# A macaron block on eight cores: five idle matmuls in place of twenty ahead of the first weight product, and none in place of nineteen behind the first logits

## The chip, the cores and the metric

The kernel runs on all eight cores of one Trainium2 chip (trn2, two dies of four cores). Each core computes one of the eight sequences of the batch, with the same program and the same weights; no core speaks to another. The metric is the device time in microseconds of the slowest core of an execution, and of several executions the median.

## The reference, cut to what matters

Three residual steps on x, an array of 8 x 2048 x 512 in fp32: half a tree network, a gated linear recurrence along the tokens, half a tree network again (the same weights as the first). Each works on a layer norm of x.

```
def tree(x, Wq, routers, leaf_values, Wout_w, Wout_b):       # 512 wide, 255 routers, 256 leaves
    gate = sigmoid((x @ Wq.T) @ routers.T)
    leaf_prob = product of gate or 1 - gate along each path, 8 levels
    return (leaf_prob @ leaf_values) @ Wout_w.T + Wout_b

def recurrence(x, Wa, Wx, ba, bx, Lam):
    r, i = sigmoid(x @ Wa + ba), sigmoid(x @ Wx + bx)
    at = sigmoid(Lam) * exp(-r * log(8))
    bt = sqrt(1 - at * at) * (i * x)
    return y with y[t] = at[t] * y[t - 1] + bt[t]

x = x + 0.5 * tree(layernorm(x), ...)
x = x + recurrence(layernorm(x), ...)
x = x + 0.5 * tree(layernorm(x), ...)
```

## The kernel before, in words

A core holds its 2048 tokens as 16 tiles of 128 in SBUF and works on them in five groups of 2, 4, 4, 4 and 2 tiles (SIZES). Each group passes through the first tree (logits1, leaves1, ffn1), the recurrence (rows2, gates, y) and the second tree (logits3, leaves3, ffn3), the groups staggered, so that one group's matmuls run beside another group's vector work. Every fp32 product is made of three fp16 products of high and low parts (helper `products`, L1093 and L1099), the parts scaled by powers of two that are found on the chip from the weights' largest values.

The engines' programs are written out by hand, each in its own order; on TensorE it is the order of the calls at the end of its block and then the table ORDER. Before the first group stand the weights' own products. `keep_busy` (L1028) issues matmuls of the 128 x 128 identity with itself in fp32 into a scratch bank of PSUM, which nothing reads; each appears in the trace as two matmul instructions. The start on TensorE is, in order:

- a one-column matmul (L1020), then `keep_busy(WARM_UP)`;
- `w1_products` (L1041): Wq times the routers in fp32, 16 matmuls of 256 columns, seen as 32. It waits for the routers and for the first half of Wq, and before its second half for the second half of Wq; SyncE's queue loads the routers (L268), Wq's first half (L270), the first group's x (L272), Wq's second half (L270), and then leaf values, the output weight and the rest;
- `first_rows` (L1111), transposes of the first group's normalised rows, which GpSimd makes (L357);
- `w2_products` (L1075, L1079): the leaf values times the output weight, in four pieces, with the transpose of the first product's largest values (`peak_rows`, L1053) and the spreading of its scale (`spread_scales`, L1060) between them;
- `first_logits` (L1125, L1127, L1131) and the spreading of the second scale (L1060), then `keep_busy(KEEP_WARM)`;
- `leaves1` of the first group (L1167), transposes of the leaf probabilities, which VectorE makes on its way through the tree (L719, L722, L727); `ffn1` of the first group (L1093 and L1099 on w2h and leaf1h), which also waits for the low part of the second weight (VectorE, L865); then `peaks` (L1053 and L1060), the largest values and the scale of the gate weights. Behind that scale stand VectorE's `set_scale` (L843 to L859) and ScalarE's splitting of the gate weights (L425), and behind these the second group's rows, logits and the first gates.

The two counts stand in one line, and are used in two calls:

```
WARM_UP, KEEP_WARM = 20, 19
...
def keep_busy(count):
    for _ in range(count):
        nc.tensor.matmul(psum[:, SCRATCH_BANK, 0:P], ident[:, :], ident[:, :], start=True, stop=True)

keep_busy(WARM_UP)
...
first_logits()
keep_busy(KEEP_WARM)
```

Of the kernel before, what the change touches and what calls it, by code (L numbers as in the profile page):

```python
# [30 lines left out]
def macaron_kernel(nc, x_in, w_a, w_x, columns, w_q, routers, leaf_values, w_out, b_out, out):  # L31
# [25 lines left out]
    ROOT = 2.0 ** 7  # L57
    HIDDEN_SCALE = ROOT * 2.0 ** (DEPTH - 1)
    TOP = 14
    WARM_UP, KEEP_WARM = 20, 19  # L60
    EXPONENT = 0x7F800000

    ROOT_SCALE = (0.5 / XN) ** 2
# [1218 lines left out]
def build_program(nc, shapes):  # L1282
    args = [nc.dram_tensor(f"in_{name}", shape, mybir.dt.float32, kind="ExternalInput").ap()
            for name, shape in shapes]
    args.append(nc.dram_tensor("out_x", shapes[0][1], mybir.dt.float32, kind="ExternalOutput").ap())
    macaron_kernel(nc, *args)
# [41 lines left out]
```

How the kernel before makes its waits and increments, by code:

```python
        def wait(eng, semaphore, count):  # L201
            if count > 0:
                eng.wait_ge(semaphore, count)
# [61 lines left out]
        @block.sync  # L266
# [14 lines left out]
            def move_squares(n, g):  # L281
                if g is None or g in DIRECT[n]:
                    return
                sp.wait_ge(squared_up[n], squared_tiles(n, g))
                if n == 2:
                    wait(sp, scaled, KD * (g - 1))
                source = as_squares(squares_b if n == 2 else squares, g)
                to = as_squares(columns_of(n, g), g)
                for q in range(QUADS):
                    sp.dma_start(to[:, q, :, :], source[q * SQ:(q + 1) * SQ, :, :, :]).then_inc(moved[n], 16)
# [1 line left out]
            def store(g):  # L295
                n = 1 if g == LAST else 2
                for t in range(FIRST[g], FIRST[g + 1], n):
                    sp.wait_ge(added3, t + n)
                    sp.dma_start(out_t[:, t:t + n, :], resid[:, t:t + n, :]).then_inc(stored, 16)
# [7 lines left out]
            def step(s, a, b, c, d, n, n2):  # L308
                move_squares(2, a)
                move_squares(3, c)
                if n2 is not None:
                    load(n2 + 1)
                    move_squares(1, n2)
                if d is not None:
                    store(d)
            steps(step)
            sp.wait_ge(stored, 16 * ((ALL_TILES - SIZES[LAST]) // 2 + SIZES[LAST]))
# [24 lines left out]
            def normalise_rows(n, g, tiles):  # L343
                pool.wait_ge(row_scale[n], 3 * g + 3)
                if n == 2 and g and g - 1 not in DIRECT[n]:
```

## Time and profile before

| what | us |
| --- | --- |
| median of three runs | 283.6 |
| lowest and highest run | 283.02, 285.72 |
| the profiled execution | 286.64 |
| span of its slowest core (core 6) | 284.4 |
| median span of cores 0 to 3, clock 0.957 | 275.6 |
| median span of cores 4 to 7, clock 0.863 | 283.5 |

A span goes from a core's first to its last instruction; the execution's own time holds 2.2 us more than the slowest span. Times in the trace count from the start of each core's span. The granted clock is the share of full speed (2.4 GHz) that TensorE was allowed; in the profiled execution cores 4 to 7 were granted 0.81 from about 14.5 to 175 us, and cores 0 to 3 were not.
TensorE has a matmul in flight for 254.0 us of core 6's span, VectorE is busy for 213.8, ScalarE for 146.9 and GpSimd for 123.8. The engine that is busiest over the whole span isn't the bound of every stretch; the chain of waits, below, tells which engine each stretch hangs on.

### The profile page before, as it was taken

The page shows a single profiled execution, that of the slowest core. Times are in us where ns is not written, and L with a number is a line of the kernel's source. Part 1 is how long each engine was busy: PE and PEld are TensorE (multiplying, and loading weights), DVE is VectorE, ACT ScalarE, POOL GpSimd, SP SyncE. Part 2 cuts the span into 40 slices and gives each one's busy share as a digit, 9 for nine tenths or more (in the row PEclk, how much of TensorE's full clock was granted, in tenths as well). Part 3 has the DMA queues.
Part 4 walks back from the last instruction along what each step waited for, and adds up shares of the span by engine and source line. Part 5 has one row for each costly group of instructions (what it writes and reads, how often), then busy time and mean ns, then how long its engine had stood idle before and what let it go on. Part 6 is the DMA issues. An engine that isn't in the chain of part 4 may idle for free.

```text
span 284.4 us, 4009 instructions; the slowest of 8 cores (272.5 to 284.4 us)
## 1 busy us (share of the span) xinstructions
PE 254.0 (89%) x1396; PEld 159.7 (56%) x1396; DVE 213.8 (75%) x476; ACT 146.9 (52%) x243; POOL 123.8 (44%) x149
## 2 busy tenths in 40 slices
PE   5999887896998899999999999998999688849595
PEld 5973574773587344755444844446656576548362
DVE  2227595999694999594399978996989966984945
ACT  6011264675072836426876428968287499802310
POOL 1060260468064813907589315658055365524300
PEclk9988888887688688888888888999999999968889
DMA  6999500000007123060330330530305600001115
GB/s 120 309 336 312 181 0 0 2 0 1 2 0 154 71 48 100 0 144 6 74 74 2 50 100 2 117 104 2 74 0 106 192 1 1 2 0 74 39 37 221
DMA packets 11205, 21.75 MB, mean 76 GB/s; under 512 B 1073, under 2 KB 3121, under 8 KB 10930
## 3 DMA queue, kind: packets, MB, share of 16 engines
q1 hardware_dynamic: 11040, 21.50, 27.5%
q8 instruction: 11, 0.18, 0.3%
q14 instruction: 8, 0.07, 0.1%
q10 hardware_dynamic: 146, 0.01, 0.0%
HBM read 9.44 MB, written 4.19 MB: 48 GB/s over the span
## 4 chain that ended last, share of the span: by engine, by line
PE 56%; DVE 25%; ACT 8%; issue 4%; POOL 3%; DMA 2%; SPq 1%; ACTq 0%; DVEq 0%; POOLq 0%
PE psum L1093 28%; PE psum L1099 14%; DVE prob L722 7%; PE psum L1075 3%; DVE state L789 3%; PE psum L1041 3%; PE psum L1028 3%; POOL n3l L368 3%; PE psum L1214 2%; DMA norm<-squares 2%; DVE leaf L722 2%; DVE state L781 2%; PE psum L1167 2%; DVE squares L821 2%; DVE wal L865 1%
## 5 line engine op out<-in xcount | busy, mean ns | idle before, releaser
L357 POOL TENSOR_SCALAR norm<-resid,neg_mean,rstd 128x512 f32<-128x512 f32 x48 | 50.0, 1076 | 1.6
L335 POOL TENSOR_SCALAR var_eps<-moments 128x4 f32<-128x4 f32 (+1 forms) x15 | 3.7, 244 | 88.3 <-DVE moments L678 87.8
L673 DVE BATCH_NORM_STATS2 stats<-resid 128x6 f32<-128x512 f32 x48 | 30.9, 678 | 8.3 <-DMA resid<-in_x 8.3
L1093 PE MATMUL psum<-n2h,wah 128*128 128x512 f16 (+1 forms) x80 | 28.3, 371 | 2.4 <-ACT n2h L486 1.8
L477 ACT ACTIVATE gate<-psum,scales 128x512 f32<-128x512 f32 x16 | 10.6, 683 | 37.8 <-PE psum L1099 34.8
L1093 PE MATMUL psum<-n2h,wxh 128*128 128x512 f16 (+1 forms) x80 | 28.5, 369 | 0.0
L1093 PE MATMUL psum<-n2h,wxl 128*128 128x512 f16 (+1 forms) x80 | 28.5, 369 | 0.0
L1093 PE MATMUL psum<-n2h,wal 128*128 128x512 f16 (+1 forms) x80 | 28.3, 371 | 0.0
L722 DVE SCALAR_TENSOR_TENSOR prob<-gate,prob 128x8 f32<-128x8 f32 (+5 forms) x100 | 26.2, 303 | 1.7
L368 POOL TENSOR_TENSOR n2l<-cols,n2h 128x512 f16<-128x512 f32 (+1 forms) x20 | 19.7, 1012 | 16.7 <-ACT n2h L486 11.9
L789 DVE TENSOR_TENSOR_SCAN state<-decay,carry,state 128x512 f32<-128x512 f32 (+1 forms) x16 | 21.7, 1415 | 0.0
L437 ACT ACTIVATE tanh_r<-psum,columns_s,scales 128x512 f32<-128x512 f32 (+1 forms) x20 | 13.7, 687 | 14.5 <-PE psum L1099 14.5
L1099 PE MATMUL psum<-n2l,wah 128*128 128x512 f16 (+1 forms) x80 | 20.9, 366 | 0.0
L1099 PE MATMUL psum<-n2l,wxh 128*128 128x512 f16 (+1 forms) x80 | 20.9, 363 | 0.0
L368 POOL TENSOR_TENSOR n3l<-norm,n3h 128x512 f16<-128x512 f32 (+1 forms) x12 | 15.1, 1289 | 11.4 <-ACT n3h L486 11.3
L467 ACT ACTIVATE tanh_i<-psum,columns_s,scales 128x512 f32<-128x512 f32 (+1 forms) x20 | 13.6, 689 | 12.1 <-PE psum L1099 11.6
L1093 PE MATMUL psum<-w1h,n3h 128*128 128x256 f16 x64 | 17.8, 309 | 0.4 <-ACT tanh_r L437 0.4
L1093 PE MATMUL psum<-w1l,n3h 128*128 128x256 f16 x64 | 17.7, 307 | 0.0
L1093 PE MATMUL psum<-w2h,leaf1h 128*128 128x512 f16 x36 | 15.8, 439 | 1.6 <-ACT leaf1h L431 0.9
L771 DVE SCALAR_TENSOR_TENSOR cols<-tanh_i,cols 128x512 f32<-128x512 f32 (+1 forms) x20 | 12.1, 621 | 6.6 <-ACT tanh_i L467 6.6
L719 DVE TENSOR_SCALAR prob<-gate 128x4 f32<-128x4 f32 (+1 forms) x20 | 3.0, 206 | 17.2 <-ACT gate L477 17.1
L1214 PE MATMUL psum<-ident,state 128*128 128x128 f32 x64 | 9.3, 305 | 7.3 <-DVE state L789 7.3
(145 smaller groups left out, 607.5 us busy)
## 6 DMA issues: line engine op xcount, KB each, us to landing
out_x<-resid SPq DMA_DIRECT2D x7, 512.0 KB, 3.0
resid<-in_x SPq DMA_DIRECT2D x3, 1024.0 KB, 20.8
cols<-squares_b SPq DMA_DIRECT2D x12, 256.0 KB, 4.7
norm<-squares SPq DMA_DIRECT2D x12, 256.0 KB, 4.6
norm<-in_w_q SPq DMA_DIRECT2D x2, 512.0 KB, 9.8
resid<-in_x SPq DMA_DIRECT2D x2, 512.0 KB, 7.7
norm<-in_w_out SPq DMA_DIRECT2D x2, 512.0 KB, 12.0
state<-in_w_x SPq DMA_DIRECT2D x1, 1024.0 KB, 17.7
```

Of the source, the lines that this page charges most:

```text
L357: nc.gpsimd.tensor_scalar(to, of, neg_mean[n][:, at:at + 1], rstd[n][:, at:at + 1], ALU.add, ALU.mult).then_inc(normed[n], 1)
L368: nc.gpsimd.tensor_tensor(split_view(nl[n][:, k, :], g), by_token(columns_of(n, g), g, k), split_view(nh[n][:, k, :], g), ALU.subtract).th ...
L437: nc.scalar.activation(tanh_r[c % 2][:, tokens(g)], psum[:, gate_bank(g, c, 0), tokens(g)], ACT.Tanh, bias=ba_half[:, c:c + 1], scale=act_ ...
L467: nc.scalar.activation(tanh_i[c % 2][:, tokens(g)].rearrange("p (q t j) -> p t q j", q=QUADS, t=SIZES[g]), split_view(psum[:, gate_bank(g, ...
L477: nc.scalar.activation(gates[:, 2 * j:2 * j + 2, :].rearrange("p t n -> p (t n)"), psum[:, banks[j], :], ACT.Tanh, scale=act_scale[:, W_1: ...
L673: nc.vector.bn_stats(stats[n][:, at, :], resid[:, at, :]).then_inc(stat[n], 1)
L722: nc.vector.scalar_tensor_tensor(under[:, :, :, side], t, sign_of, probs[:, 0:size, n:2 * n], ALU.add, ALU.mult)\
L771: nc.vector.scalar_tensor_tensor(cols, tanh_i[c % 2][:, tokens(g)].rearrange("p (q n) -> p q n", q=QUADS), 1.0, cols, ALU.add, ALU.mult).t ...
L789: nc.vector.tensor_tensor_scan(state[:, c, tokens(g)], decay[:, c, tokens(g)], state[:, c, tokens(g)], carry[:, c:c + 1] if g else 0.0, AL ...
L1093: nc.tensor.matmul(o, *pairs_[q], start=(q == 0), stop=False)
L1099: last = nc.tensor.matmul(o, *pairs_[q], start=False, stop=stop)
L1214: last = nc.tensor.transpose(psum[:, BANKS["y", g][t], c * P:c * P + P], state[:, c, t * P:t * P + P], ident[:, :])
```

## The change

The two counts are lowered: five matmuls of the identity in place of twenty between the one-column matmul and `w1_products`, and none in place of nineteen between `first_logits` with its scale and `leaves1`.

```diff
@@ -57,7 +57,7 @@
     ROOT = 2.0 ** 7
     HIDDEN_SCALE = ROOT * 2.0 ** (DEPTH - 1)
     TOP = 14
-    WARM_UP, KEEP_WARM = 20, 19
+    WARM_UP, KEEP_WARM = 5, 0
     EXPONENT = 0x7F800000
 
     ROOT_SCALE = (0.5 / XN) ** 2
```

On TensorE, at the start of the program (the row of L1028 is `keep_busy`, that of L1041 `w1_products`, that of L1111 `first_rows`; a row counts matmuls, of which the trace shows two instructions each where they are in fp32):

```order
 L1007 UNCONDITIONAL_BRANCH
 L1020 MATMUL psum<-one,sign_row 128x1
-L1028 MATMUL psum<-ident 128x128 x20
+L1028 MATMUL psum<-ident 128x128 x5
 L1041 MATMUL psum<-root,norm 128x256 x16
 L1111 MATMUL psum<-ident,norm 128x128 x8
```

Nothing changes its place; fifteen matmuls are gone from one row. On TensorE again, from the last of the first group's logits (L1131) over the scale of the second weight (L1060) to the leaf transposes (L1167) and the first matmul of ffn1 (L1093):

```order
 L1131 MATMUL psum<-w1l,n1h 128x256 x4
 L1060 MATMUL psum<-scale_rows,ones_row 128x3
-L1028 MATMUL psum<-ident 128x128 x19
 L1167 MATMUL psum<-ident,leaf 128x128 x4
 L1093 MATMUL psum<-w2h,leaf1h 128x512
```

The row of nineteen is gone and its neighbours now stand next to each other. The other four engines issue the same instructions in the same order as before.

## Rows read from the trace of the kernel before

**Rows 1.** Spans and mean granted TensorE clock, by core and die.

```profile
core 1: 278.5 us, clock 0.951
...
core 3: 278.2 us, clock 0.945
...
die 0 (median of its cores): 275.6 us, clock 0.957
die 1 (median of its cores): 283.5 us, clock 0.863
```

**Rows 2.** Chain that ended last, core 6: start us, us, what, with its count.

```profile
10.91 7.51 PE psum L1041 x32
...
25.74 4.43 PE psum L1075 x8
...
40.62 1.21 DVE w2l L865
41.88 1.23 PE psum L1093 x4
```

**Rows 3.** PE's timeline, core 6: start us, us, operation, [idle before it, releaser].

```profile
3.40 7.51 PE L1028 MATMUL psum<-ident 128*128 128x128 f32 x40
...
34.69 5.35 PE L1028 MATMUL psum<-ident 128*128 128x128 f32 x38
40.31 0.92 PE L1167 MATMUL psum<-ident,leaf 128*128 128x128 f32 x4 [0.27 <-DVE leaf L722]
...
45.03 0.44 PE L1053 MATMUL psum<-ident,peak 128*1 128x128 f32 x2
```

**Rows 4.** VectorE's timeline of core 6 behind ffn1.

```profile
45.50 0.41 DVE L843 TENSOR_REDUCE peak_row<-psum 1x2 f32<-1x256 f32 x1 [3.02 <-PE psum L1053]
```

**Rows 5.** Wq's two halves (L270), core 6: issues, and from issue to landing.

```profile
L270 SPq DMA_DIRECT2D norm<-in_w_q x2: 467/530/593, 1.5 to 2.6; - x2
...
DMA to landing us min/median/max: 8.9/9.8/10.8
```

**Rows 6.** PE's timeline of core 0.

```profile
3.40 6.41 PE L1028 MATMUL psum<-ident 128*128 128x128 f32 x40
10.65 7.14 PE L1041 MATMUL psum<-root,norm 128*128 128x256 f32 x32 [0.83 <-DMA norm<-in_w_q]
...
32.55 4.51 PE L1028 MATMUL psum<-ident 128*128 128x128 f32 x38
38.25 0.87 PE L1167 MATMUL psum<-ident,leaf 128*128 128x128 f32 x4 [1.19 <-DVE leaf L722]
39.81 0.39 PE L1093 MATMUL psum<-w2h,leaf1h 128*128 128x512 f16 x1 [0.70 <-DVE w2l L865]
...
42.41 0.38 PE L1053 MATMUL psum<-ident,peak 128*1 128x128 f32 x2
```

**Rows 7.** PE's timeline of core 1.

```profile
3.41 7.68 PE L1028 MATMUL psum<-ident 128*128 128x128 f32 x40
...
40.08 0.40 PE L1093 MATMUL psum<-w2h,leaf1h 128*128 128x512 f16 x1 [0.70 <-DVE w2l L865]
...
44.37 0.38 PE L1053 MATMUL psum<-ident,peak 128*1 128x128 f32 x2
```

**Rows 8.** Idle matmuls at the start, PE's timeline of core 3.

```profile
3.41 6.16 PE L1028 MATMUL psum<-ident 128*128 128x128 f32 x40
```

**Rows 9.** A stretch of core 1: us, PE busy (matmuls), granted clock, DMA.

```profile
40.40:43.70 3.30, 3.30 (x10) 0.50 0.00 0
```

**Rows 10.** Stretches of core 6 around a long wait of PE, same columns.

```profile
245.00:247.00 2.00, 2.00 (x11) 1.00 0.00 0
247.90:252.50 4.60, 0.12 (x1) 0.90 0.00 0
252.60:258.00 5.40, 5.40 (x26) 0.50 0.00 0
```

**Rows 11.** First scans (L789), core 0, then core 1: ns, first and last start.

```profile
L789 DVE TENSOR_TENSOR_SCAN state<-decay,state x4: 666/667/684, 98.6 to 100.4; 128x256 f32<-128x256 f32 x4
...
L789 DVE TENSOR_TENSOR_SCAN state<-decay,state x4: 666/667/685, 102.6 to 104.4; 128x256 f32<-128x256 f32 x4
```

## The prediction, made before the changed kernel ran

> **What bounds the kernel now.** I read four views in this order. The spans by core first: cores 0 to 3 end between 272.5 and 278.5 us at nearly full clock, cores 4 to 7 about 8 us later at 0.86 [rows 1], so there are two dies to add up for. Then the chain of waits of core 6, for the stretch of the change. From 10.91 us the chain is TensorE's without a break: the first weight product (32 instructions in 7.51 us), the first rows, the second weight product, whose last eight instructions alone take 4.43 us [rows 2]. Then it goes over VectorE's tree to the low part of the second weight (40.62), and back to TensorE for ffn1 at 41.88 [rows 2]. Third, TensorE's timeline, for what the idle matmuls touch. On core 6 the first lot runs from 3.40 to 10.91 and the product follows at once; the second runs from 34.69 to 40.04, and the leaf transposes behind it still wait 0.27 us for VectorE [rows 3]. So the second lot delays nothing. The first lot delays almost nothing: core 0 ends its forty at 9.81 and then waits 0.83 us for Wq's first half [rows 6]; core 6 ends them some 0.5 us after that half has landed (issued at about 1.5, 8.9 us to landing, so at 10.4) [rows 3, 5]. Last, what hangs on ffn1: the gate weights' largest values stand behind it on TensorE (45.03) [rows 3], and VectorE had waited 3.02 us for them [rows 4]. Nothing absorbs a late ffn1.
>
> **What the idle matmuls do for the clock.** Removing work that delays nothing can gain next to nothing; the question is what TensorE is granted without it. Three places of the trace answer. (1) The first lot is slow itself: 40 instructions take 7.51 us on core 6, 6.41 on core 0, 7.68 on core 1, 6.16 on core 3, while 38 of the same form take 4.51 at full clock, 0.119 us each, so 4.75 for 40 [rows 3, 6 to 8]. The engine begins at the lower level, 1.2 GHz, and reaches 2.4 GHz within this lot; that costs 1.4 to 2.9 us, at present at the expense of matmuls that nobody reads. (2) On core 6, TensorE was granted 1.00 while it worked (245 to 247 us), then had next to nothing for 4.6 us, and ran the following 5.4 us at 0.50, which is 1.2 GHz [rows 10]. (3) Core 1 had ended its second lot and was half idle around 38 to 40 us; from 40.4 to 43.7 it was granted 0.50 [rows 9], and its ffn1 took 4.29 us (40.08 to 44.37) where core 0's at full clock took 2.60 (39.81 to 42.41): 1.69 us for twelve matmuls [rows 6, 7].
>
> **The change part by part.**
> - Fifteen idle matmuls (30 instructions) go ahead of the first product. The five that stay begin at 3.40 and are ten instructions; at twice 0.119 us they end at about 5.8. Wq's first half lands at 10.4 on core 6 [rows 5], so TensorE now waits 4.6 us or more where it had been busy: as long as the wait in (2). Start of the product: earlier by the 0.5 us that core 6 was late, by nothing on core 0; I take -0.3 us.
> - The product then pays for the cold start instead. I take the price from the first lots, since it is the same transition: between 1.4 and 2.9 us; the eight cores' lots take 6.80 us on average (a mean over their timelines, of which four stand in the rows), so 2.05. The low end of what could be is 0, if five matmuls were enough. It is on the path: the rows, the second product and the first logits are queued behind it on TensorE, and the largest values of the first product are what VectorE waits for. Where the product waited for Wq's second half too, a slow first half hides up to some 0.4 us.
> - Nineteen idle matmuls (38 instructions) go behind the first logits. No time is gained (cover: VectorE's tree, which ends after them on both cores). TensorE is now idle from 34.7 to 40.3 on core 6 and from 32.6 to 38.3 on core 0, 5.6 us, longer than the wait in (2). The leaf transposes and ffn1 then run at half the clock. The transposes hide behind the low part of the second weight (TensorE still waits 0.70 us for it on core 0 [rows 6]). For ffn1 the one measured price is core 1's 1.69; if all twelve ran slow it would be twice 2.60 less 2.60, so 2.6; at the least 0.6, if the clock came back early. I take 1.7 for a core at full clock, and 1.3 for one at 0.81, where the slow level costs less beside the usual one.
> - The sum: -0.3 + 2.05 + 1.7 = 3.45 at full clock, 3.05 at 0.81. Core 1 has paid the second price already, so it moves by some 2; core 3 (278.2) pays both and ends at 281.7 in place of core 1's 278.5, so that die's end moves by 3.2 [rows 1]. I take 3.3 for the chip. Against the profiled execution, 286.64, that is 289.9; that execution lies 3.0 above the median of the runs, 283.6, to which I add the same 3.3: 286.9.
> - Does it last? Core 1 was 1.96 us behind core 0 at 44.37 against 42.41 [rows 6, 7], and its first scans begin at 102.6 against 98.6 [rows 11]. The delay isn't won back; it had grown by 2 us. Later waits decide afresh which cores are granted 0.50 there, and a shifted schedule draws those anew. That adds some 1.5 us of scatter to either side.
>
> **A rule weighed.** The Trainium skill ("TensorE: Matmul & The Clock Gate", "What's actually happening") says that the ramp costs under 1% of a typical kernel's span and isn't worth fitting. By that rule the whole change would stay within measurement, at most 2.8 us for a ramp. The rows here price one ramp at 1.4 to 2.9 us, which agrees, but the change makes two of them visible.
>
> **The rivals.**
> - *One ramp only*: the slow stretch of the product is hidden (by Wq's second half, or because five matmuls are enough), or ffn1 finds the clock back. For it: cores whose product waited for a transfer. Against: the product's successors wait for nothing but it. Time: 283.6 + 1.7 to 2.0 = 285.5.
> - *Nothing happens*: the clock doesn't depend on these matmuls, and only the earlier start counts: 283.6 - 0.3 = 283.3. Against it stand rows 9 and 10.
> - *Faster, through the power limit.* Cores 4 to 7 were granted 0.81 from about 14.5 us, while all cores ran dense matmuls, and their die ended 283.5 - 275.6 = 7.9 us later [rows 1]. If the idle matmuls are what brings a die to that level, their absence would keep it away: 283.6 - 7.9 + 3.3 = 279.0. It decides for the better once the level comes 42% later or goes (3.3 of 7.9). Against: cores 0 to 3 issued the same matmuls and kept full clock, and the level set in when the product ran, with the other lot still to come. The same page of the Trainium skill states such a limit for a die on which three cores run dense matmuls, and that it depends on the data, operands of all zeros or ones not reaching it. The identity is nearly all zeros, which speaks against this rival too.
> - *Longer*: the half clock lasts through the second group's logits and first gates, for TensorE has pauses there. All of ffn1 slow (2.6), the dearest start (2.9) and a further 1.5 us: 283.6 + 7.0 - 0.3 = 290.3.
>
> **How the numbers follow.** A measurement of this kernel tells about 1% (2.8 us) from no change. Both ramps paid, 286.9: 0.68, and by itself from 285.3 to 289.0. One ramp: 0.15. Nothing: 0.07. Longer: 0.06. Faster: 0.04. The range reaches from 284.3 to 289.6: below it lie nothing and faster, above it longer. The forecast lies only 0.5 us above the 1% bound (286.4); of the first case a quarter falls below it, and one ramp lies below it. So slower by over 1%: 0.51 + 0.06 and a little of one ramp, 0.59; faster by over 1%: 0.03; within 1%: 0.38.
>
> **What would show it.** In the changed kernel's profile TensorE waits for Wq's first half from about 6 us on every core; the first product takes 8.5 to 10.5 us instead of 7.1 to 7.7; stretches around 39 to 43 us show a clock of 0.50 on nearly all cores; ffn1 takes 3.8 to 5.2 us; and ScalarE's and VectorE's work on the gate weights begins 3 to 4 us later. I am wrong if the product takes 7 us after its wait, if the clock is 1.00 (or 0.81) in ffn1, or if the first scans aren't later although both are seen.

## The result and the profile after

The changed kernel takes 285.99 us (median of 14 runs, 284.56 to 287.88), the kernel before beside it 284.59 (14 runs). The ratio is 1.0067, with a 95% interval of 1.0035 to 1.0099: slower by 0.7%, some 1.9 us. (Executions in which a die was held at a lower clock for most of its span are left out of this ratio and of those of the first eight experiments.) The forecast was 286.9 us, 3.3 us more than before. The time lies in the range, the direction is right and the size was too large; slower by over 1%, held the likeliest outcome, didn't come. That 286.9 lies only 0.9 us from the measured 285.99 is partly luck: it was added up from 283.6 us, the median of three runs, and the median of fourteen is 1.0 us higher.

The spans of the profiled execution, by core and die:

```profile
core 0: 280.5 us, clock 0.911
...
core 6: 285.6 us, clock 0.910
core 7: 278.6 us, clock 0.927
die 0 (median of its cores): 279.9 us, clock 0.918
die 1 (median of its cores): 283.4 us, clock 0.912
```

In the profile of before cores 4 to 7 were granted 0.81 up to 175 us, so only single stretches of the two may be held against each other [rows 1]. A profile of before without that long stretch is among the experiments.

TensorE's timeline of core 6, the core that ended last (start us, us, operation, idle time before it and what ended it), against [rows 3]:

```profile
3.26 2.51 PE L1028 MATMUL psum<-ident 128*128 128x128 f32 x10
11.00 10.15 PE L1041 MATMUL psum<-root,norm 128*128 128x256 f32 x32 [5.24 <-DMA norm<-in_w_q]
...
42.00 1.12 PE L1167 MATMUL psum<-ident,leaf 128*128 128x128 f32 x4 [5.55 <-DVE leaf L722]
43.56 0.61 PE L1093 MATMUL psum<-w2h,leaf1h 128*128 128x512 f16 x1 [0.45 <-ACT leaf1h L431]
...
48.21 0.38 PE L1053 MATMUL psum<-ident,peak 128*1 128x128 f32 x2
```

The ten idle instructions are over at 5.8 us. TensorE then waits 5.24 us for Wq's first half, and the product takes 10.15 us where it took 7.51 [rows 2]. Ahead of the leaf transposes it now waits 5.55 us instead of 0.27, and from the first matmul of ffn1 to the transposes of the largest values pass 4.65 us, where core 0 had needed 2.60 and core 1, at half clock, 4.29 [rows 6, 7].

In this profile the view of the clock gives 1.00 for the first product, as it does for the first idle matmuls, so the half clock of this stretch is read from the pace of the matmuls. This is core 6 at the product's start and near its end (stretch, its length, PE busy and matmuls begun, clock, DMA):

```profile
11.00:13.00 2.00, 2.00 (x5) 1.00 0.75 295
17.00:20.60 3.60, 3.60 (x18) 1.00 0.98 222
```

A matmul begins every 0.40 us at first and every 0.20 us later. Traffic of the DMA engines isn't the reason: in the kernel before, core 0 begins eleven in 2.35 us beside more of it.

```profile
10.65:13.00 2.35, 2.35 (x11) 1.00 1.03 417
```

The granted clock of core 2 of the same execution (stretch, its length, PE busy, clock, DMA):

```profile
34.60:37.30 2.70, 0.00 (x0) 0.50 0.00 0
37.40:44.60 7.20, 6.33 (x16) 0.50 0.01 2
44.70:60.00 15.30, 11.74 (x99) 1.00 0.00 0
```

On this core the clock is at 0.50 before ffn1 begins and through all of it, then back at 1.00; on the others it is back between 42.4 and 47.8 us. On all eight cores of this execution ffn1 ran at 0.50, at least in part; in the kernel before, core 1 alone of the first four had.

Behind ffn1 VectorE, on core 6, had waited 3.02 us for the largest values [rows 4]; now it is 4.46:

```profile
48.63 0.41 DVE L843 TENSOR_REDUCE peak_row<-psum 1x2 f32<-1x256 f32 x1 [4.46 <-PE psum L1053]
```

The chain that ended last, core 6 (start us, us, what), against [rows 2]:

```profile
1.46 9.41 DMA norm<-in_w_q
10.87 0.14 issue
11.00 10.15 PE psum L1041 x32
...
42.00 1.13 PE psum L1167 x4
43.15 0.39 ACT leaf1h L431
43.56 1.89 PE psum L1093 x4
45.45 0.85 PE psum L1099 x2
46.30 1.64 PE psum L1093 x4
47.94 0.43 PE psum L1099 x2
48.38 0.23 PE psum L1053 x2
48.63 0.42 DVE peak_row L843
```

The first link is a transfer now and no idle matmul. Both slow parts are links of this core's chain.

### The profile page after: what moved, and what is told of

It is laid out like the page before. It is cut to its first block, busy times and chain, and to the rows that moved or that the text cites. A ratio compares the mean times of both kernels' runs of the same rounds, so it can differ in the third digit from the quotient of the medians.

```text
span 285.6 us, 3873 instructions; the slowest of 8 cores (278.6 to 285.6 us)
## 1 busy us (share of the span) xinstructions
PE 236.0 (83%) x1328; PEld 147.7 (52%) x1328; DVE 212.3 (74%) x476; ACT 147.0 (51%) x243; POOL 125.3 (44%) x149
## 4 chain that ended last, share of the span: by engine, by line
PE 37%; DVE 33%; DMA 8%; POOL 8%; ACT 6%; issue 5%; SPq 3%; DVEq 0%; ACTq 0%; POOLq 0%
PE psum L1093 16%; PE psum L1099 8%; DVE state L789 6%; DVE prob L722 6%; DVE stats L673 4%; PE psum L1214 4%; PE psum L1041 4%; DMA norm<-in_w_q 3%; POOL norm L357 3%; DVE state L781 3%; DMA norm<-squares 3%; PE psum L1075 3%; POOL n3l L368 3%; SPq L293 2%; DVE resid L691 2%
## 5 line engine op out<-in xcount | busy, mean ns | idle before, releaser
L1093 PE MATMUL psum<-n2h,wah 128*128 128x512 f16 (+1 forms) x80 | 26.7, 352 | 5.0 <-ACT n2h L486 4.3
L1093 PE MATMUL psum<-n2h,wxh 128*128 128x512 f16 (+1 forms) x80 | 27.0, 352 | 0.0
L1093 PE MATMUL psum<-n2h,wxl 128*128 128x512 f16 (+1 forms) x80 | 26.8, 349 | 0.0
L1093 PE MATMUL psum<-n2h,wal 128*128 128x512 f16 (+1 forms) x80 | 26.5, 350 | 0.0
L722 DVE SCALAR_TENSOR_TENSOR prob<-gate,prob 128x8 f32<-128x8 f32 (+5 forms) x100 | 23.3, 274 | 1.7
L789 DVE TENSOR_TENSOR_SCAN state<-decay,carry,state 128x512 f32<-128x512 f32 (+1 forms) x16 | 22.6, 1470 | 0.0
L1214 PE MATMUL psum<-ident,state 128*128 128x128 f32 x64 | 12.0, 362 | 12.8 <-DVE state L789 12.8
L821 DVE STREAM_TRANSPOSE squares<-norm 128x512 uint32<-128x512 uint32 x16 | 10.8, 697 | 12.3 <-POOL norm L357 7.4
L1099 PE MATMUL psum<-n2l,wxh 128*128 128x512 f16 (+1 forms) x80 | 19.2, 340 | 0.0
L1099 PE MATMUL psum<-n2l,wah 128*128 128x512 f16 (+1 forms) x80 | 19.1, 340 | 0.1
L1167 PE MATMUL psum<-ident,leaf 128*128 128x128 f32 x64 | 10.2, 290 | 10.0 <-DVE leaf L722 9.4
L1214 PEld LDWEIGHTS psum<-ident,state 128*128 128x128 f32 x64 | 10.5, 189 | 14.0 <-DVE state L789 13.8
L1093 PE MATMUL psum<-w1h,n3h 128*128 128x256 f16 x64 | 17.3, 303 | 0.0
L1093 PE MATMUL psum<-w1l,n3h 128*128 128x256 f16 x64 | 17.0, 300 | 0.0
```

What stands on the lines that cost most here:

```text
L722: nc.vector.scalar_tensor_tensor(under[:, :, :, side], t, sign_of, probs[:, 0:size, n:2 * n], ALU.add, ALU.mult)\
L789: nc.vector.tensor_tensor_scan(state[:, c, tokens(g)], decay[:, c, tokens(g)], state[:, c, tokens(g)], carry[:, c:c + 1] if g else 0.0, AL ...
L821: nc.vector.transpose(to[:, :, :, t * SQ:(t + 1) * SQ].rearrange("p r k j -> p k r j").bitcast(u32), norm[n][:, t, :].rearrange("p (k r j) ...
L1093: nc.tensor.matmul(o, *pairs_[q], start=(q == 0), stop=False)
L1099: last = nc.tensor.matmul(o, *pairs_[q], start=False, stop=stop)
L1214: last = nc.tensor.transpose(psum[:, BANKS["y", g][t], c * P:c * P + P], state[:, c, t * P:t * P + P], ident[:, :])
```

## The experiments

Twelve kernels ran in three sets; each has its ratio to the kernel before on the same chip, with its interval. For the first eight the table also gives two figures over the cores of the runs that the ratio uses: the mean span of a core, which scatters less, and the mean span of the slowest core, which the metric goes by (2.2 us less than the time).

| kernel | ratio, interval | mean core, us | slowest core, us |
| --- | --- | --- | --- |
| before, beside the first four | | 278.40 +- 0.12 | 281.13 +- 0.19 |
| 5 and 19 | 1.0039 (1.0003 to 1.0076) | 279.43 +- 0.26 | 282.39 +- 0.38 |
| 20 and 0 | 1.0025 (0.9998 to 1.0053) | 279.79 +- 0.23 | 282.12 +- 0.21 |
| 20 and 19 again | 1.0003 (0.9975 to 1.0031) | 278.24 +- 0.13 | 281.22 +- 0.22 |
| 5 and 0 again | 1.0072 (1.0043 to 1.0102) | 280.38 +- 0.18 | 282.97 +- 0.31 |
| before, beside the next four | | 277.91 +- 0.20 | 280.91 +- 0.23 |
| a delay of 9 matmuls | 1.0027 (1.0005 to 1.0049) | 280.00 +- 0.09 | 281.98 +- 0.12 |
| 14 and 19 | 1.0012 (0.9971 to 1.0054) | 277.56 +- 0.20 | 281.28 +- 0.47 |
| 15 in a late wait | 0.9893 (0.9856 to 0.9931) | 275.37 +- 0.43 | 278.21 +- 0.47 |
| 14, 19, five later waits | 0.9835 (0.9803 to 0.9866) | 273.18 +- 0.38 | 276.53 +- 0.32 |

(+- is one standard error over the runs.)

### The two halves of the change, the kernel before and the change again

```diff
-    WARM_UP, KEEP_WARM = 20, 19
+    WARM_UP, KEEP_WARM = 5, 19
```

> Only the first count is lowered (5 and 19). Theory A (each lot prices one ramp of the clock, prices add, and a delay before 50 us lasts to the end): the first product takes 8.6 to 10.2 us in place of 7.1 to 7.7, ffn1 stays at 2.6 us on most cores, and the time is above before by about half of what both together cost, 0.5 to 2 us. Theory B (part of the delay is given back, because fewer dense matmuls mean less time at the 0.81 level): the product is as slow, but the stretches at 0.81 are fewer than in before, and the time is within 0.5 us of before or below it.

Only the first lot lowered: 1.1 us slower by the ratio, 1.0 in the mean over the cores. TensorE's timeline of its core 0:

```profile
3.26 2.50 PE L1028 MATMUL psum<-ident 128*128 128x128 f32 x10
10.43 9.01 PE L1041 MATMUL psum<-root,norm 128*128 128x256 f32 x32 [4.66 <-DMA norm<-in_w_q]
...
33.82 4.51 PE L1028 MATMUL psum<-ident 128*128 128x128 f32 x38
39.53 0.87 PE L1167 MATMUL psum<-ident,leaf 128*128 128x128 f32 x4 [1.20 <-DVE leaf L722]
...
45.38 0.38 PE L1053 MATMUL psum<-ident,peak 128*1 128x128 f32 x2
```

The product takes 9.01 us. But ffn1 is slow on this core too (41.09 to 45.38), behind nineteen idle matmuls: the second lot doesn't keep the clock on every core. It is slow on three cores of this execution.

```diff
-    WARM_UP, KEEP_WARM = 20, 19
+    WARM_UP, KEEP_WARM = 20, 0
```

> Only the second count is lowered (20 and 0). Theory A: the first product takes 7.1 to 7.7 us, the clock is 0.50 from somewhere after 34 us and ffn1 takes 3.8 to 5.2 us; the time is above before by 1 to 2 us. Theory B: ffn1 as slow, less time at 0.81 than in before, and the time within 0.5 us of before or below it.

Only the second lot left out: 0.7 us by the ratio (the interval just takes in 1), 1.4 in the mean over the cores. Here the product keeps its time and ffn1 is slow, as core 3 shows:

```profile
11.44 7.14 PE L1041 MATMUL psum<-root,norm 128*128 128x256 f32 x32 [0.59 <-DMA norm<-in_w_q]
...
39.55 0.66 PE L1167 MATMUL psum<-ident,leaf 128*128 128x128 f32 x2 [4.70 <-DVE leaf L722]
...
46.82 0.39 PE L1053 MATMUL psum<-ident,peak 128*1 128x128 f32 x2
```

The kernel before once more has no edit:

> The kernel before once more (20 and 19), for a profile beside the others. Both theories: ratio 1.000. Theory A: the sums of time at 0.81 and at 0.50 differ from those of the changed kernel only by the two stretches of the change. Theory B: clearly more time at 0.81 than the changed kernel shows (about 20 us a core).

Its ratio is 1.0003. The granted clock over 40 slices of the span (tenths, slowest core), its own first, then the changed kernel's from the first profile:

```profile
PEclk9999999997897599999987798989999989968889
```

```profile
PEclk9998966999599689899999599999999979968889
```

In neither has any core a stretch at 0.81 longer than some 15 us. So the 160 us of it that the prediction's fourth rival hung on are no property of the idle matmuls: they are absent in the kernel with all of them. The dips that both rows have, between 63 and 107, at about 150 to 160 and behind 245 us, stand at much the same places in both kernels, behind other waits; the dip of the second row at 36 to 50 us is the change's. Added up over the spans, the kernel before has 29 us a core at 0.50 and the two profiles of the change 39; the first product isn't in these sums, as the view has it at 1.00. At 0.81 it has 22 us a core, the change 30 and 15: no trend with the idle matmuls.

The changed kernel again:

> The changed kernel once more (5 and 0), on the same chip as its two halves. Theory A: the excess of it over before is the sum of those of the halves. Theory B: it is less than the sum. Either: between 0.5 and 2 us above before, and the second group's row transposes (L1226) begin 2 to 3.5 us later than in before.

Ratio 1.0072, mean over the cores +1.98 (0.22), slowest core +1.84 (0.36). The halves add up to 0.39% + 0.25% = 0.64% in the ratio, and to 1.03 + 1.39 = 2.4 us in the mean: additive, within the errors. Theory A stands. The second group's row transposes begin 1.9 us later than in before, run again (means over the cores), just under what was expected.

**The sum over eight cores.** From the timelines of all cores, one execution each, I averaged three steps over the kernels with twenty idle matmuls at the start (before, 20 and 19, 20 and 0) and over those with five (5 and 19, and the change twice):

| step, us | 20 at the start | 5 at the start |
| --- | --- | --- |
| landing of Wq's first half to the product | 0.29, 0.21, 0.24 | 0.11, 0.12, 0.12 |
| the product, its start to the first rows | 7.58, 7.31, 7.16 | 8.86, 9.39, 9.13 |
| the first rows to the first logits | 10.95, 10.71, 10.71 | 10.35, 10.43, 10.36 |

The product costs 1.8 us more (1.9 without the first profile, whose cores 4 to 7 were at 0.81), its start gains 0.1 in these profiles, and the step behind it takes 0.4 us less (0.3 without the first). Waits that a later product hides explain little of that. On core 1 of the kernel before, run again, the first rows wait for GpSimd,

```profile
18.24 1.09 PE L1111 MATMUL psum<-ident,norm 128*128 128x128 f32 x8 [0.41 <-POOL norm L357]
```

and the second product waits for its weight on core 3 of the first profile:

```profile
18.07 1.10 PE L1075 MATMUL psum<-norm,root 128*128 128x512 f32 x2 [0.70 <-DMA norm<-in_w_out]
```

A later product finds both ready. But over the eight cores of a profile these two waits come to 0.05 to 0.2 us on average, and that for GpSimd is counted in the row of the product. The third row of the table follows the granted clock: on cores at 1.00 the step takes 9.9 to 10.0 us in all six profiles unless it holds the wait for the weight, and on cores at 0.81 to 0.83 it takes 11.5 to 11.8. Here are core 2, at 0.81, and core 0 of the kernel before, run again:

```profile
18.20:30.00 11.80, 11.75 (x29) 0.81 0.97 317
17.85:27.80 9.95, 9.73 (x29) 1.00 1.01 327
```

The mean clock over the eight cores in this step was 0.91 in each of the three profiles with twenty and 0.94 in each of the three with five, which is the 0.3 to 0.4 us. Whether the idle matmuls cause that isn't shown: with fourteen, below, it was 1.00 in one execution and 0.97 in another.

The start of the product needs more profiles too, as the three above had late transfers. Over the eight profiles of kernels with twenty idle matmuls at the start, 64 cores, Wq's first half lands at 9.8 us on average and the product begins at 10.3, because the idle matmuls often end later than the landing. Over the four with five, 32 cores, it lands at 9.7 and begins at 9.7. So the earlier start is worth about 0.5 us and not 0.1.

For ffn1, from its first matmul to the transposes behind it, the means are 3.09, 2.81 and 3.23 us with nineteen idle matmuls ahead and 4.27, 4.60 and 4.55 without: 1.4 us.

The halves also add up in place. The transposes of the largest values behind ffn1 begin on average at 43.2 us in the kernel before, run again, and at 42.8 in that with fifteen in a late wait, which is the same up to there; at 44.1 with 5 and 19, at 44.5 with 20 and 0, and at 45.9 and 45.0 in the change. That is 1.1, 1.5 and 2.5 us later, and the spans became 1.0, 1.4 and 2.0 us longer.

### A delay without a loss of clock

Nine idle matmuls between ffn1 and the transposes of the largest values.

```diff
             def gate_peaks(g):
+                keep_busy(9)
                 peak_rows(GATES_READY, GATE_COLS)
```

> The kernel before with nine idle matmuls (2.1 us at full clock) between ffn1 and the transposes of the gate weights' largest values, so a delay of the same size and place as that of the change, without a loss of clock. Theory P (a delay there lasts to the end): 1.5 to 2.5 us above before. Theory Q (the part after 50 us gives some of it back): 0.3 to 1.2 us above.

On core 4 the idle matmuls stand between ffn1 and the transposes:

```profile
43.34 2.17 PE L1028 MATMUL psum<-ident 128*128 128x128 f32 x18
45.35 0.38 PE L1053 MATMUL psum<-ident,peak 128*1 128x128 f32 x2
```

The two measures part here. By the ratio the 2.1 us cost 0.8 (0.1 to 1.4), as theory Q had it; in the mean over the cores they cost 2.09 (0.22), all of it, as theory P had it. The slowest core moved by 1.07 (0.26) only, because the cores of an execution lie closer together: their standard deviation is 1.34 us in place of 1.81. So a core doesn't win the delay back, but the slowest of eight carried less than the mean. Why the scatter fell wasn't found.

### Fourteen idle matmuls at the start

```diff
-    WARM_UP, KEEP_WARM = 20, 19
+    WARM_UP, KEEP_WARM = 14, 19
```

> Fourteen idle matmuls at the start, nineteen behind the first logits. Theory R (in before, the twenty end 0.5 to 1 us after Wq's first half has landed, so the change's earlier start of the product was worth 0.8 us and not the 0.3 of the prediction): the product starts at 9.4 to 10.2 us on average in place of 10.4 to 10.6, with its 7.1 to 7.6 us nearly kept, and the time is 0 to 1 us below before. Theory S (the start is set by the transfer alone): the product starts as in before, and the time is the same or, where the clock falls back in the wait, above it.

No difference (mean -0.35, 0.28; slowest +0.37). Theory R's premise holds, with 0.5 us between landing and start over the eight profiles with twenty, but its gain didn't come: in this execution the transfers landed late (10.3 us on average), and the product took 8.2 us and not 7.1 to 7.6. Core 2 shows why fewer is a risk: its transfer landed late, the wait was long, and the product slow all the same.

```profile
3.26 5.02 PE L1028 MATMUL psum<-ident 128*128 128x128 f32 x28
12.18 8.83 PE L1041 MATMUL psum<-root,norm 128*128 128x256 f32 x32 [3.90 <-DMA norm<-in_w_q]
```

Here the view has the low clock too, within the product:

```profile
14.00:17.00 3.00, 3.00 (x9) 0.51 1.04 298
```

### The opposite edit in later waits

If idle matmuls carry the clock over a wait, there are other waits that could have them. First only the longest near the end, ahead of the last group's y transposes; they write a bank that the transposes overwrite.

```diff
             def y_transposes(g):
+                take(BANKS["y", g][0], (added2, FIRST[g] + 1))
+                fill(BANKS["y", g][0], {LAST: 15}.get(g, 0))
                 pe.wait_ge(scanned, KD * (g + 1))
                 for t in range(SIZES[g]):
-                    take(BANKS["y", g][t], (added2, FIRST[g] + t + 1))
+                    if t:
+                        take(BANKS["y", g][t], (added2, FIRST[g] + t + 1))
```

Here `fill(bank, count)` is `keep_busy` into a given bank.

> The kernel before with fifteen idle matmuls (3.5 us) in the wait of 4.6 us ahead of the last group's y transposes, at about 245 us. If TensorE's idle time is what halves its clock there, the stretch of 0.50 at 245 to 252 us goes on every core and the time falls by 1.5 to 3 us; if the idle matmuls don't matter, the clock is 0.50 there still and the time is unchanged.

3.0 us faster (ratio 0.9893), the most that filling one wait gave. The stretch at 0.50 behind the wait is gone on all eight cores. Core 2 of the kernel before, run again, with the stretch after the wait at 0.50:

```profile
241.00:246.00 5.00, 1.03 (x5) 1.00 0.00 0
246.30:249.50 3.20, 2.88 (x14) 0.50 0.00 0
```

and core 2 with the fifteen, where 1.25 us of wait are left and the clock stays:

```profile
240.44 3.51 PE L1032 MATMUL psum<-ident 128*128 128x128 f32 x30
245.20 1.09 PE L1221 MATMUL psum<-ident,state 128*128 128x128 f32 x8 [1.25 <-DVE state L789]
```

```profile
241.00:245.00 4.00, 2.95 (x27) 1.00 0.00 0
245.00:250.00 5.00, 4.80 (x44) 1.00 0.00 0
```

The eight transposes take 1.09 us instead of 1.97.

Then five waits, with fourteen at the start:

```diff
-    WARM_UP, KEEP_WARM = 20, 19
+    WARM_UP, KEEP_WARM = 14, 19
...
+                fill(BANKS["y", g][0], {1: 12, 3: 8, LAST: 15}.get(g, 0))
...
+                if fresh and g == 1:
+                    fill(gate_bank(g, 0, 0), 12)
...
+                    if k == 0 and lo is leaf3_lo and g == LAST - 1:
+                        fill(banks[k], 10)
```

> Fourteen idle matmuls at the start, and others in five later waits of TensorE (12 ahead of the first gates of group 1, 12 and 8 ahead of the y transposes of groups 1 and 3, 15 of group 4, 10 ahead of the leaf transposes of group 3 in the second tree). Theory A: the time at clock 0.50 falls from some 28 us a core to under 12, and the time falls by 4 to 8 us. Theory B (idle matmuls draw the power level of 0.81): the time at 0.81 rises by as much, and little is gained.

4.7 us faster (ratio 0.9835), with a mean clock of 0.961 to 0.987 on the eight cores of its profile, where the kernel before, run again, had 0.918 to 0.965. The time at 0.50 fell from 29 to 12 us a core, and that at 0.81 didn't rise (13 us a core, 22 before), against theory B. The one late wait had given 3.0 of the 4.7.

### Four kernels on a chip held down

The last set ran on another chip, where the kernel before took 293.5 us: in each of its 17 executions some cores were granted less than 0.90 on average. The ratios mix that in, and nothing here rests on them. Beside each I give the mean span of the cores whose mean clock was above 0.92 (none lay between 0.912 and 0.927). For the kernel before it is 277.6 us (0.4; 44 cores).

```diff
-                keep_busy(9)
+                keep_busy(18)
```

> Eighteen idle matmuls (4.2 us) where the kernel of the delay had nine, between ffn1 and the transposes of the gate weights' largest values. Theory P (every core carries a delay to its end; the slowest core shows less only because the scatter over the cores fell): the mean over the cores is 4.0 to 4.4 us above before, and the time 3 to 4.4 us. Theory Q (later waits give about half back): the mean 1.5 to 3 us above before.

Ratio 1.0160 (1.0059 to 1.0261), 4.7 us for 4.2 us of delay at full clock; the interval reaches from 1.7 to 7.7. The cores above 0.92 take 282.0 us (0.9; 14 cores), 4.3 us (1.0) more than before. Both agree with theory P, but don't exclude Q.

The change on top of the five filled waits, and its control:

```diff
-    WARM_UP, KEEP_WARM = 14, 19
+    WARM_UP, KEEP_WARM = 5, 0
```

> The changed kernel's counts, 5 and 0, with idle matmuls in the five later waits. If the ramps at the start and in ffn1 have a price of their own, this kernel is 1.5 to 3 us above the same one with 20 and 19. If the later filling pays for everything, they are equal.

```diff
-    WARM_UP, KEEP_WARM = 14, 19
+    WARM_UP, KEEP_WARM = 20, 19
```

> The counts of before, 20 and 19, with idle matmuls in the five later waits: the control for the run above. Expected 4 to 6 us below before, within 0.5 us of the kernel with 14 in place of 20.

Ratios 0.9959 (0.9909 to 1.0009) and 0.9741 (0.9649 to 0.9832): the control is ahead by 2.2%, and how much of that comes from the chip's lower clock can't be told. The cores above 0.92 take 275.3 us (0.3; 40 cores) against the control's 273.3 (0.3; 26 cores): 2.0 us (0.4) for the change, as without the filled waits. So the later filling doesn't pay for the two cold starts.

Last, 23 behind the first logits and nine more idle matmuls inside ffn1 of group 1, ahead of its low parts:

```diff
-    WARM_UP, KEEP_WARM = 14, 19
+    WARM_UP, KEEP_WARM = 20, 23
...
+                if between:
+                    fill(*between)
                 for q in range(len(late[0])):
...
+                                     (banks[1], 9) if first and t == 0 else None)
```

> As the control, with 23 in place of 19 behind the first logits, and nine more idle matmuls (2.1 us) in the wait of 2.9 us inside ffn1 of group 1. Expected: the stretches at 0.50 around 39 to 44 and 65 to 73 us go, and the time is 5 to 8 us below before, 1 to 2 below the control.

The ratio is 0.9798 (0.9710 to 0.9885), no better than the control's. But the two stretches at 0.50 are gone on all eight cores of the profile, and the cores above 0.92 take 269.8 us (0.2; 30 cores), 3.5 us (0.4) less than the control's. Some cores of the profile:

```profile
core 0: 283.0 us, clock 0.880
core 1: 281.0 us, clock 0.886
core 2: 267.2 us, clock 0.994
core 3: 269.4 us, clock 0.994
core 4: 268.3 us, clock 0.994
```

Core 2 ends at 267.2 us, with 4 us at 0.50 in all; cores 0 and 1, held at 0.81 for more than half of the span, end 14 to 16 us later. Whether the slowest core gains as much on a chip at full clock wasn't tried.

## Why the prediction was right in direction and too large

- *Removing the idle matmuls gains next to nothing by itself.* Right in kind: the earlier start is worth 0.5 us, over all profiles with twenty and with five, where 0.3 was taken.
- *Both cold starts fall on work that counts.* Right, and shown by the halves: 5 and 19 slows the product, 20 and 0 slows ffn1, and the prices add.
- *The price in the product, 2.05 us.* Measured 1.8 to 1.9: the price read from the idle lots was nearly that of the product.
- *"It is on the path", and that the product's successors wait for nothing but it.* Nearly right: the waits for GpSimd's rows and for the output weight, which the prediction put at nothing, hide 0.1 us or so on average; the second stands on core 3 of the profile that was read.
- *The time at 0.81 behind the product.* The prediction took it as all or nothing, in its fourth rival, and put it at nothing in the sum. Between the first rows and the first logits the profiles with five had less of it, worth 0.3 to 0.4 us. That step was missing; what sets it is open.
- *The price in ffn1, 1.7 us at full clock.* Mis-sized: 1.4 over eight cores. The prediction counted core 1 as having paid already, but took the full price for the chip. With nineteen idle matmuls there, one core ran ffn1 at half clock in the first profile, one in its repeat, three with 5 and 19, two with the delay of nine, one with 14 and 19, and none with fifteen in a late wait. Such cores pay nothing more.
- *The sum, 3.3 us for the slowest core.* Too large, with no single term to blame. The measured terms give -0.5 + 1.8 - 0.4 + 1.4 = 2.3; the mean over the cores rose by 2.0 (0.2), the slowest core by 1.8 (0.4), the ratio says 1.9 and 2.0. Each term is uncertain by a few tenths, which covers the 0.3 between 2.3 and 2.0.
- *The delay lasts to the end.* Right for the mean over the cores, by the delay without a loss of clock; the first scans, too, begin 2.2 and 3.3 us later in the two profiles of the change than in before, run again. For the slowest of eight cores it isn't a rule, as that run also shows.
- *The rivals.* One ramp only: excluded, both are in the profile. Nothing: excluded by the interval. Faster through the power limit: the 7.9 us of it are excluded, as the long stretch at 0.81 is missing from an execution with all idle matmuls; a few tenths of the kind are open, as said. Longer: not seen; the clock was back by 47.8 us on every core of both profiles.

The Trainium skill ("TensorE: Matmul & The Clock Gate", "What's actually happening") holds the ramp to be under 1% of a typical span. The two ramps of the change, 0.39% and 0.25% by the ratios, agree with it, and the rule would have given a better forecast than the sum did: within 1%. Its section "HAM oscillation — how this bites in real kernels" says that a long enough wait between bursts of matmuls throws the clock back, each time anew. The filled waits agree: filling five waits, with fourteen idle matmuls at the start, was worth 1.65%.

## What to carry to other kernels

Idle matmuls in a wait of TensorE cost little while the wait covers them, and where they hold the clock they save up to half the time that the next stretch would take at 0.50. Judge them by what the next work would pay at half clock, not by the work they are. Place them in the waits whose next link is on the path (here one near the end gave 3.0 of 4.7 us), and read the granted clock of the stretch behind each wait to find these. A price read from one core of one profile has to be checked against the other cores: some wait elsewhere, some are held at 0.81, and some have paid it already. On eight cores it is the mean over the cores that shows a small edit, though the slowest core is what counts.

## What was not expected of the hardware

A lot of idle matmuls that ends 1.2 us ahead of the next work doesn't always hold the clock: with nineteen of them, core 0 of the kernel with 5 and 19 still ran ffn1 from 41.55 us on at half speed, while others ran it at full. Which cores those were changed from one execution to the next. The cores also differ more than expected under one program: 276.5 to 279.8 us in the profile of the kernel before, run again, at mean clocks of 0.918 to 0.965, and a standard deviation over the cores of 1.8 us in its runs.
